# Two row tiles share one summed flag, one load and one branch in a top-p graph kernel

**Profiler page.** How to read it: one execution, slowest core, us unless ns; L and a number is a source line. 1 busy time by engine, 2 the same in 40 slices (tenths; PEclk the granted TensorE clock), 3 DMA queues, 4 the chain that set the end, 5 groups by cost and what they waited for, 6 DMA issues and landing times.

```text
span 933.0 us, 10273 instructions
## 1 busy us (share of the span) xinstructions
PE 804.8 (86%) x3647; PEld 642.2 (69%) x3647; DVE 632.6 (68%) x1270; ACT 347.2 (37%) x516; POOL 121.5 (13%) x156
## 2 busy tenths in 40 slices
PE   2756899999989888988988699987887889999997
PEld 1644688887667777766765487666666667877885
DVE  6466999974648878328877868689889777850000
ACT  4655332323121221235786863024555543330000
POOL 2400100000000000000000000002555620002350
PEclk9987899999998999979998899999888999999999
DMA  8921557453420110346345576510113457936772
GB/s 289 298 60 46 213 199 266 169 229 116 154 77 28 46 46 27 110 162 234 134 154 182 171 262 222 182 58 23 47 58 118 152 163 249 296 112 244 265 257 99
DMA packets 72998, 145.00 MB, mean 155 GB/s; under 512 B 6458, under 2 KB 42526, under 8 KB 67680
## 3 DMA queue, kind: packets, MB, share of 16 engines
q1 hardware_dynamic: 72928, 144.18, 44.8%
HBM read 98.04 MB, written 46.13 MB: 155 GB/s over the span
## 4 chain that ended last, share of the span: by engine, by line
PE 52%; DVE 28%; ACT 9%; issue 5%; DMA 3%; DVEq 1%; SPq 0%; POOL 0%; ACTq 0%
PE ACC L1997 33%; PE ACC L2015 7%; ACT X L1095 5%; DVE X L1578 4%; DVE cand L1568 4%; DVE X L1596 3%; PE ACC L1915 2%; PE BIG L1969 2%; DVE E L1648 2%; PE BIG L1981 2%; PE BIG L1932 2%; DMA PAN<-panels_d 2%; PE ACC L1902 1%; DVE state L1355 1%; ACT E L966 1%
## 5 line engine op out<-in xcount | busy, mean ns | idle before, releaser
L1997 PE MATMUL ACC<-XA,PAN 128*128 128x512 f32 (+3 forms) x1452 | 350.9, 400 | 20.0 <-DMA PAN<-panels_d 9.3
L1997 PEld LDWEIGHTS ACC<-XA,PAN 128*128 128x128 f32 (+3 forms) x1452 | 270.3, 188 | 86.8 <-issue 12.4
L1443 DVE SCALAR_TENSOR_TENSOR X<-E,state 128x1354 bf16<-128x1354 f32 (+1 forms) x69 | 109.3, 1631 | 0.1
L1095 ACT ACTIVATE X<-E,state 128x1354 bf16<-128x1354 f32 (+1 forms) x60 | 84.7, 1414 | 13.7 <-DVE state L1539 13.7
L1997 PE MATMUL ACC<-XB,PAN 128*128 128x512 f32 (+3 forms) x363 | 82.7, 390 | 0.0
L1997 PEld LDWEIGHTS ACC<-XB,PAN 128*128 128x128 f32 (+3 forms) x363 | 66.7, 184 | 15.8
L1009 ACT CAST PAN<-BIG 128x1408 fp32r<-128x1408 f32 x33 | 43.9, 1330 | 75.5 <-PE BIG L1981 75.3
L2202 PE MATMUL ACC<-XB,PAN 128*128 128x512 f32 (+3 forms) x242 | 66.0, 434 | 0.0
L797 POOL TENSOR_TENSOR STG<-STG,AR 128x512 f32<-128x512 f32 x8 | 10.7, 1335 | 414.1 <-DMA STG<-in_x_dram 411.8
L2202 PEld LDWEIGHTS ACC<-XB,PAN 128*128 128x128 f32 (+3 forms) x242 | 51.2, 212 | 13.0
L1023 ACT ACTIVATE STG<-ACC,state 128x512 f32<-128x512 f32 (+1 forms) x22 | 15.1, 688 | 114.2 <-PE ACC L1997 61.5
(11 more groups left out here) (265 smaller groups left out, 1121.8 us busy)
## 6 DMA issues: line engine op xcount, KB each, us to landing
PAN<-panels_d SPq DMA_DIRECT2D x22, 1408.0 KB, 6.3
panels_d<-PAN SPq DMA_DIRECT2D x11, 1408.0 KB, 5.7
E<-panels_d SPq DMA_DIRECT2D x8, 1408.0 KB
AR<-in_adj_dram SPq DMA_DIRECT2D x10, 677.0 KB, 6.1
E<-in_adj_dram SPq DMA_DIRECT2D x10, 640.0 KB
ht_d<-XB SPq DMA_DIRECT2D x22, 256.0 KB, 3.5
XB<-ht_d SPq DMA_DIRECT2D x11, 512.0 KB, 4.5
xat_d<-XB SPq DMA_DIRECT2D x11, 512.0 KB, 3.5
```

What stands on the lines that cost most here:

```text
L1095: last = nc.scalar.activation(X[0:R, N + 8:2 * N + 8].bitcast(BF16)[:, o:o + N], Et(i), f, bias=minus_try[0:R, i:i + 1], accum_out=out_[0: ...
L1443: nc.vector.scalar_tensor_tensor(out=scratch(len(evaluated))[0:R, :], in0=Et(i), scalar=t_try[0:R, i:i + 1], in1=Et(i), op0=ALU.is_gt, op1 ...
L1997: last = nc.tensor.matmul(acc[0:R, :], pan(slot, ph)[0:c, k * P:k * P + R], nat(rhs, rh, k), start=(m == 0), stop=(m == n - 1))
```

**Old kernel.**

- Time, median of 3 runs: 939.09 us (935.51 to 941.43)
- Profiled execution: its own time, span: 934.74 us, 933.0 us
- Mean granted clock of PE, share of full speed: 0.945
- PE busy: 804.8 us, 86% of the span, 3647 instructions
- DVE busy: 632.6 us, 68%, 1270 instructions
- ACT busy: 347.2 us, 37%, 516 instructions
- POOL busy: 121.5 us, 13%, 156 instructions
- Chain that ended last: PE 52%, DVE 28%, ACT 9%, issue 5%, DMA 3%

**Reference program.**

```python
def adj_from_feats(Xa):                      # 1354 x 1354
    logits = (Xa @ W1) @ W2 @ (Xa @ W3).T
    # sort each row, keep the largest until their sum reaches P_TOP = 0.9
    keep = arange(n) < sum(cumsum(softmax(sorted_logits)) < P_TOP) + 1
    return softmax(where(kept, logits, -inf))

for s in range(2):
    A = adj_from_feats(Xa)
    Xf = R @ Xf                              # R: adjacency with row sums 1
    Xa = A @ Xa
    Z = Z + (Xf @ U1s[s] + Xa @ U2s[s])
x1 = x + layernorm(h + Z) * gamma + beta
out = x1 + 1e-8 * ones @ normalised(S) @ relu(layernorm(x1))   # second network
```

**Modification.** Eleven flag numbers for each step become NF = 6: the second tile of a pair adds its flags to the first tile's column, PE sums the column once, and `weigh` takes a pair: one load and one branch, then the weights of both tiles. The places of `weigh` and of `join_flags` in the queues of DVE and PE move with it. The body of the branch becomes `more_rounds(i)`, run for both tiles.

```diff
+        NF = -(-NT // 2)
+        def tiles_of(q):
+            return [i for i in (2 * q, 2 * q + 1) if i < NT]
...
         def flag_sum(m):
+            b = 1 if m < NF or 0 < m - NF < NF - 1 else 0
+            return BIG[b][0:1, NW + m:NW + m + 1]
...
                 # choose(s, i), its end
-                if NT * s + i:
-                    dve.wait_ge(flags_joined, NT * s + i)
-                nc.vector.tensor_tensor(flag[0:R, 0:1], reach[0:R, i:i + 1], T[0:R, i:i + 1],
-                                        ALU.is_lt).then_inc(flags_made, 1)
+                if i % 2 == 0:
+                    if NF * s + i // 2:
+                        dve.wait_ge(flags_joined, NF * s + i // 2)
+                    made = nc.vector.tensor_tensor(flag[0:R, 0:1], reach[0:R, i:i + 1], T[0:R, i:i + 1], ALU.is_lt)
+                    if i < NT - 1:
+                        link(made)
+                else:
+                    made = nc.vector.scalar_tensor_tensor(out=flag[:, 0:1], in0=reach[:, i:i + 1], scalar=T[:, i:i + 1],
+                                                          in1=flag[:, 0:1], op0=ALU.is_lt, op1=ALU.add)
+                if i in (i // 2 * 2 + 1, NT - 1):
+                    made.then_inc(flags_made, 1)
...
-            def weigh(s, i):
+            def weigh(s, q):
+                dve.wait_ge(flags_joined, NF * s + q + 1)
+                link(nc.vector.tensor_scalar(flag[0:1, 1:2], flag_sum(NF * s + q), 1.0, None, ALU.min))
                 short = dve.value_load(flag[0:1, 1:2].bitcast(I32), min_val=0, max_val=2 ** 30)
                 with dve.If(short > 0):
+                    for i in tiles_of(q):
+                        more_rounds(i)
+                        dve.drain()
+                for i in tiles_of(q):
+                    weights(s, i)
+            # weights(s, i): the reciprocal and the subtraction E - X, as before
...
             # DVE, step 1
             weigh(0, 0)
+            rg1_step(10)
             choose(0, 2)
-            rg1_step(10)
-            weigh(0, 1)
...
             for i in range(NT):
-                if i + 2 < NT:
-                    weigh(0, i + 2)
...
                 if i + 1 < NT:
                     panel_low_part(NT + i + 1)
+                if i % 2 == 0 and i // 2 + 1 < NF:
+                    weigh(0, i // 2 + 1)
...
             # DVE, step 2
             for j in range(NT - 1):
-                weigh(1, j)
+                if j % 2 == 0:
+                    weigh(1, j // 2)
...
-            weigh(1, NT - 1)
+            weigh(1, NF - 1)
...
             # PE, end of R @ Xf in step 1
-                    if i == NT - 2:
-                        join_flags(0)
...
                 if i == NT - 2:
-                    join_flags(1)
+                    join_flags(0)
...
             # PE, step 1, tile i
-                if i == 0:
-                    join_flags(2)
-                graph_product(i, (NT + i) % 2, XA, ACC[0]).then_inc(product_made, 1)
-                if i + 3 < NT:
-                    join_flags(i + 3)
+                split = 8 if i % 2 == 0 and i // 2 + 1 < NF else 0
+                if split:
+                    graph_product(i, (NT + i) % 2, XA, ACC[0], blocks=(0, split))
+                    join_flags(i // 2 + 1)
+                graph_product(i, (NT + i) % 2, XA, ACC[0], blocks=(split, NT)).then_inc(product_made, 1)
...
             # PE, end of R @ Xf in step 2, after the product of tile i
-                if i == NT - 2:
-                    join_flags(NT)
-            join_flags(NT + 1)
+            join_flags(NF)
...
             # PE, step 2, after the product of tile i
-                if i + 2 < NT:
-                    join_flags(NT + i + 2)
+                if i in (1, 3, 5, 7, 8):
+                    join_flags(NF + (i + 2) // 2)
```

More of the change, by code:

```diff
@@ L1612, in drained, with more_rounds @@
+                if i in (i // 2 * 2 + 1, NT - 1):
+                    made.then_inc(flags_made, 1)
             def drained(ins):
                 dve.drain()
-            def weigh(s, i):
+            def more_rounds(i):
                 R = rows(i)
-                dve.wait_ge(flags_joined, NT * s + i + 1)
-                link(nc.vector.tensor_scalar(flag[0:1, 1:2], flag_sum(NT * s + i), 1.0, None, ALU.min))
+                nc.vector.tensor_copy(cum[0:R, 0:1], reach[0:R, i:i + 1])
+                dve.drain()
+                with dve.Fori(0, MORE_ROUNDS):
+                    round_of_eight(i, drained)
+                nc.vector.memset(turn, 0.0)
+                dve.drain()
+                nc.vector.tensor_tensor(turn[0:R, 0:1], cum[0:R, 0:1], T[0:R, i:i + 1], ALU.is_lt)
+                dve.drain()
+                nc.vector.transpose(turned_flags, turn)
+                dve.drain()
+                nc.vector.tensor_reduce(small[:, 1:2], turned_flags, AX.X, ALU.max)
+                dve.drain()
+                counts = [dve.value_load(small[q:q + 1, 1:2].bitcast(I32), min_val=0, max_val=2 ** 30)
+                          for q in range(0, P, 32)]
+                for q in range(4):
+                    with dve.If(counts[q] > 0):
+                        with dve.Fori(0, ALL_ROUNDS):
+                            round_of_eight(i, drained)
+                        dve.drain()
+                    dve.drain()
@@ L1620, in weigh @@
+            def weigh(s, q):
+                dve.wait_ge(flags_joined, NF * s + q + 1)
+                link(nc.vector.tensor_scalar(flag[0:1, 1:2], flag_sum(NF * s + q), 1.0, None, ALU.min))
                 short = dve.value_load(flag[0:1, 1:2].bitcast(I32), min_val=0, max_val=2 ** 30)
                 with dve.If(short > 0):
[L1622 to L1641, removed]
+                    for i in tiles_of(q):
+                        more_rounds(i)
                         dve.drain()
+                for i in tiles_of(q):
+                    weights(s, i)
+            def weights(s, i):
+                R = rows(i)
@@ L1952, in join_flags @@
                 pe.wait_ge(flags_made, m + 1)
-                if m < NT:
-                    pe.wait_ge(panel_low, NT + m - 1)
-                elif m - NT < 2:
+                if m == NF:
                     pe.wait_ge(part_made, NT)
```

**After the run.**

| | before | after |
|---|---|---|
| Time, median | 939.08 us (4 runs, 935.51 to 941.43) | 968.43 us (4 runs, 967.8 to 968.81) |
| Profiled execution: its own time, span | 934.74 us, 933.0 us | 967.80 us, 966.0 us |

What follows compares the result with a forecast made beforehand. DVE was taken to set the pace in most of both attention stages, in step 1 only up to the sixth tile. From 939.1 us, 6 won in step 1 and 5 lost in step 2 gave about 938 us, between 930 and 947.

Steps and rivals of the forecast that it cites:

- 5 lost in step 2: Step 2's attention: the first pair's late flags leave DVE about 7 us behind, later pairs return 2.4; last product 5 later.
- A pair saves a load and a branch: At each pair's flag on DVE: one load and branch fewer, 1.75 us in step 1, about 1.1 in step 2.
- Step 1 wins 6 us: Step 1's attention, tiles up to the sixth: two tiles take about 25 us throughout, start slightly earlier; gain about 6 us.
- In step 2 DVE waits through the last R product: Start of step 2's attention: flags joined after the 7.90 us product; PE's first panel some 3 us later, DVE about 7 behind.
- The four following pairs give 2.4 us back: Step 2, after the first pair: each saves about 1.1 us, waits about 0.5 for joining its flags; 2.4 regained in all.
- The way to be slower that it named: PE, idle before pairs, runs first products at lower clock: 29 to 31 us a pair, about 949 us; slower outcome's chance 0.21.

Runs made afterwards that it cites:

- the short branch: The changed kernel with the second tile's further rounds left out of the branch's body, so that it is as long as before: 945.42 us, ratio 1.008 to the kernel before.
- the early join: The changed kernel with the first pair's flags in step 2 joined ahead of the last R product instead of behind it: 959.26 us, ratio 1.0207 to the kernel before.

**Why the prediction was wrong.**

The prediction was 938 us, between 930 and 947: 6 us won in step 1, 5 lost in step 2. The kernel took 968.43 us. The main cause of the outcome is the branch. Its body holds the further rounds of two tiles, is never entered in this data, and is jumped over at every pair. With the second tile's rounds taken out of the body, and all else left as changed, the kernel took 945.42 us: 23.0 of the 29 us came back. The second cause is the first pair of step 2, whose flags are joined behind the last R product; joined ahead of it alone, 959.26 us. With both edits the time is 937.4 us, the kernel before's within 0.3%. The time with the short body, 945.42 us, lies in the predicted range, but by luck: in that trace step 1 won 9.4 us, not 6, and step 2 lost 22.8, not 5 (168.1 us instead of 145.3 from the end of the last R product to the turning behind step 2's last product).

- **A pair saves a load and a branch: 1.75 us in step 1, 1.1 in step 2.** This is the step that failed. The number of loads and branches fell from 22 to 12, but the price was taken from a jump over one tile's code. The idle time behind the load was 0.9 to 1.6 us before (2.1 once), and 3.4 to 4.8 us at nine of the ten pairs after; the two tiles that stand alone, with a short body, kept 1.2. Twelve jumps cost 38.5 us in the changed kernel, more than 22 had cost (29.4). Doubling the bodies of the kernel before, with nothing paired, brought 72.8 us of such waiting and 971.2 us of time. In each of the nine long waits of the changed kernel, and in each of the sixteen with doubled bodies, a packet of the instruction queue q14 starts 1.75 to 1.97 us before DVE goes on; in their nine short waits (1.2 to 1.7 us) none starts. The Trainium skill bears on it, on the page "Runtime: NRT & Kernel Launch", section "Instruction fetch mechanics": "A taken branch whose target isn't in the current 2-page window forces a DMA fetch of the target page before execution can continue". The traces agree, with the packet in every long wait and in no short one of these two kernels. Why one pair and six doubled bodies escaped it stays open.
- **Step 1 wins 6 us.** It won nothing: its last projection began at 408.58 us, before at 407.58. The mechanism was there, and the jump ate it: with the short branch that projection began at 398.17 us, 9.4 us sooner than before.
- **In step 2 DVE waits through the last R product and falls about 7 us behind, PE's first panel about 3.** Right in its mechanism. DVE waited 12.46 us for the flags, where it had waited 6.27 for the single one. With the short branch, so without the long jump, the first weights came 8.1 us later against the end of that product than before, and PE's first panel 3.2 us. Joining the flags early won 9.2 us with the long branch and 8.0 with the short one.
- **The four following pairs give 2.4 us back.** This failed too, and in its sign. Weights came every 29 to 36 us a pair instead of 27.6, and still at 29 to 33 with the short branch and the early join, where step 2's attention stays 15 us longer than before. The sum took DVE's queue alone for the pace; the joining of a pair's flags stands behind PE's second product, so DVE waited 1.9 to 4.7 us for it, not 0.5.
- **The way to be slower that it named**, PE idle before each pair and then at the lower clock, with 29 to 31 us a pair and 949 us: all were seen (5.4 us idle, a panel turned in 2.61 us instead of 1.42, and 28 to 33 us a pair and 945.42 us with the short branch), but the low clock does not set the time. With PE kept busy through the gaps its first tiles ran at the full clock, and the kernel took 948.49 us against 945.42. The timeline of that run shows what was slow instead: PE's second product waits for ACT, ACT for POOL, and POOL's last 2.8 us of work for a reciprocal that DVE makes only after the first `choose` of the pair; then follow the join, the branch and the weights, on which PE's next pair waits. That this loop sets the 29 to 33 us is read from one trace; no run took a link of it away.

**What to carry to other kernels.**

Price a branch by the code that it jumps over, not by the number of branches: merging two tests that guard long, never taken bodies can cost more than both. Keep the rare body as short as before, or put it where it need not be jumped over (which no run here tried). When two items share one flag, look where the engine that forms the flag stands in its own queue at that moment; a flag joined one product later holds back everything behind it.

**What the runs showed of the hardware that was not expected.**

A jump over VectorE's code, with the same body and nothing taken, left VectorE idle for 1.2 to 1.7 us at some places and for 2.7 us or more at others: six short and sixteen long among 22 in the kernel before with doubled bodies, one short and nine long among the ten pairs after. Each of these long waits, and none of these short ones, has the start of a packet of the instruction queue q14 in it. With the bodies of one tile all jumps but the first of a run lay between 0.9 and 1.8 us.

Keeping TensorE busy through a gap of 3 us kept its clock up in the tile behind the gap (a granted clock of 1.00 instead of 0.68 in a panel's turning, and 1.42 us for it instead of 1.96; 5.20 us for 22 products instead of 6.52), and won no time, as the wait moved to the next tile.
